# Layer norm's high parts made in two halves, and a setup bias formed in three PSUM banks in place of four

**Profile.** How to read it: one execution, slowest core, us unless ns; L and a number is a source line. 1 busy time by engine, 2 the same in 40 slices (tenths; PEclk the granted TensorE clock), 3 DMA queues, 4 the chain that set the end, 5 groups by cost and what they waited for, 6 DMA issues and landing times.

```text
span 418.2 us, 9814 instructions
## 1 busy us (share of the span) xinstructions
PE 401.8 (96%) x3828; PEld 301.1 (72%) x3828; DVE 314.2 (75%) x806; ACT 210.3 (50%) x404; POOL 160.8 (38%) x162
## 2 busy tenths in 40 slices
PE   7999998999999999999999999999999998999992
PEld 4455547999558999974899999468999953444671
DVE  6886887997786686795776588596668777478884
ACT  5444644633684431249634032892231267896385
POOL 1007845372652732155364212644522261000374
PEclk9999999999999999999999999999999999999997
DMA  6420000003054000111700003070000005700067
GB/s 188 108 46 2 1 0 2 3 2 101 0 114 90 2 2 2 57 48 41 160 0 0 0 0 100 0 200 1 0 0 0 1 0 207 297 0 0 2 195 208
DMA packets 35913, 22.79 MB, mean 54 GB/s; under 512 B 17311, under 2 KB 34350, under 8 KB 34862
## 3 DMA queue, kind: packets, MB, share of 16 engines
q1 hardware_dynamic: 35460, 22.23, 18.9%
q10 hardware_dynamic: 426, 0.20, 0.2%
HBM read 9.84 MB, written 8.39 MB: 44 GB/s over the span
## 4 chain that ended last, share of the span: by engine, by line
PE 77%; DVE 12%; ACT 6%; POOL 2%; issue 2%; DVEq 0%; POOLq 0%; ACTq 0%
PE banks L1424 19%; PE banks L1426 19%; PE banks L1425 19%; PE banks L1824 7%; DVE s L1128 4%; PE banks L1778 3%; DVE stats L1231 2%; PE banks L1838 2%; ACT s L802 2%; PE banks L1783 2%; ACT feats L863 1%; PE banks L1830 1%; ACT z_all L817 1%; DVE mv L1236 1%; POOL rstd L556 1%
## 5 line engine op out<-in xcount | busy, mean ns | idle before, releaser
L1424 PE MATMUL banks<-coef,feats 128*128 128x128 f16 x576 | 97.2, 219 | 1.3 <-DVE scratch L1078 1.3
L1425 PE MATMUL banks<-coef,feats 128*128 128x128 f16 x576 | 97.2, 219 | 0.0
L1426 PE MATMUL banks<-coef,feats 128*128 128x128 f16 x576 | 97.2, 219 | 0.0
L587 POOL TENSOR_TENSOR s_x<-s,s_x 128x512 f16<-128x512 f32 x24 | 30.8, 1282 | 74.9 <-ACT s_x L771 51.8
L1424 PEld LDWEIGHTS banks<-coef,feats 128*128 128x128 f16 x576 | 56.4, 98 | 1.7 <-DVE scratch L1078 1.4
L1425 PEld LDWEIGHTS banks<-coef,feats 128*128 128x128 f16 x576 | 56.4, 98 | 0.1
L1426 PEld LDWEIGHTS banks<-coef,feats 128*128 128x128 f16 x576 | 56.4, 98 | 0.0
L802 ACT ACTIVATE s<-s,shift,rstd 128x128 f32<-128x128 f32 x64 | 26.3, 482 | 42.9 <-POOL shift L558 42.9
L1128 DVE SCALAR_TENSOR_TENSOR s<-banks,s 128x512 f32<-128x512 f32 x64 | 42.1, 687 | 7.6 <-PE banks L1426 6.2
L605 POOL TENSOR_TENSOR feats<-x_all,feats 128x512 f16<-128x512 f32 x24 | 27.6, 1160 | 31.6 <-ACT feats L757 31.1
L771 ACT ACTIVATE s_x<-s 128x512 f16<-128x512 f32 x24 | 15.0, 625 | 43.9 <-DVE s L1128 37.7
(11 more groups left out here) (269 smaller groups left out, 1072.1 us busy)
## 6 DMA issues: line engine op xcount, KB each, us to landing
s<-in_x SPq DMA_DIRECT2D x16, 256.0 KB, 3.6
x_kept<-s_x SPq DMA_DIRECT2D x4, 1024.0 KB, 4.5
x_all<-x_kept SPq DMA_DIRECT2D x4, 1024.0 KB, 8.6
out<-feats SPq DMA_DIRECT2D x15, 256.0 KB, 2.8
z_all<-in_adj SPq DMA_DIRECT2D x4, 256.0 KB, 3.5
z_all<-in_L_gnn_W SPq DMA_DIRECT2D x2, 128.0 KB, 3.8
out<-feats ACTq DMA_DIRECT2D x1, 128.0 KB, 3.1
out<-feats SPq DMA_DIRECT2D x1, 128.0 KB, 3.5
```

Of the source, the lines that this page charges most:

```text
L587: pool.tensor_tensor(split_block(q, 1), blocks[q], split_block(q, 0), ALU.subtract).then_inc(b_lo, 1)
L1424: pe.matmul(dst, sta[0], mov[0], start=first, stop=False)
L1425: pe.matmul(dst, sta[0], mov[1], start=False, stop=False)
L1426: return pe.matmul(dst, sta[1], mov[0], start=False, stop=last)
```

**Old kernel.**

| what | value |
|---|---|
| time, median of 3 runs | 421.35 us (420.01 to 421.43) |
| time of the profiled execution | 420.42 us |
| its span | 418.2 us |
| TensorE busy (matmul) | 401.8 us, 96% |
| VectorE busy | 314.2 us, 75% |
| ScalarE busy | 210.3 us, 50% |
| GpSimd busy | 160.8 us, 38% |
| chain that ended last | TensorE 77%, VectorE 12%, ScalarE 6%, GpSimd 2%, issue 2% |
| granted TensorE clock, mean | 0.993 of full speed |

**Computes.**

```python
x = _layernorm(x + _L0_gnn_ref(x, adj, ...))   # 8 Euler steps of a linear graph ODE
x = _layernorm(x + _L1_gnn_ref(x, adj, ...))   # A_hat @ x, linear, batch norm, relu, linear, batch norm

def euler_step(h, _):                          # inside _L0_gnn_ref
    ax = jnp.einsum('nm,bmd->bnd', adj_mx, h)
    f = alph * 0.5 * (ax - h) + h @ w_eff - h + x0
    return (h + dt * f, None)
```

**Patch.** Two things are changed. In the layer norm, ScalarE no longer scales four rows and then makes the high part of the whole block; it scales two rows (one batch each), makes the high part of this half, and does the same with the other two. `x1_hi` counts halves now: TensorE waits for the half of the batch that it takes next, and GpSimd's `x1_low` for both. In the setup, the matmul of `bias_3` into bank 5 is gone; each of `bias_0` to `bias_2` gets a second matmul of 128 columns behind its own 384, which forms one third of the fourth tile's bias, and ScalarE copies that third out with one more activation per bank. The wait for `l3_whole` ahead of `bias_3` is gone with it.

```diff
-            + list(zip([f"bias_{t}" for t in range(T)], (7, 3, 1, 5))))
+            + list(zip([f"bias_{t}" for t in range(T - 1)], (7, 3, 1))))
...
             def x1_low(n, q, nth):
-                pool.wait_ge(x1_hi, nth + 1)
+                pool.wait_ge(x1_hi, 2 * nth + 2)
...
-            for t in range(T):
+            for t in range(T - 1):
                 act.wait_ge(matmuls_done, U[f"bias_{t}"] + 1)
+                act.activation(bias[:, t, T - 1, :], room(f"bias_{t}")[:, K3 * D:(K3 + 1) * D], ACT.Copy,
+                               scale=1.0 / T_SCALE if t else 1.0)
...
-                    for r in range(GB):
-                        row = h_block[q][:, r * D:(r + 1) * D]
-                        ins = act.activation(row, row, ACT.Identity, scale=rstd[:, n, r:r + 1],
-                                             bias=shift[:, n, r:r + 1])
-                    ins.then_inc(x1_ready, 1)
-                    act.wait_ge(x1_ready, g * T + (n + 1))
-                    act.activation(split_block(q, 0), h_block[q], ACT.Copy).then_inc(x1_hi, 1)
+                    for c in range(2):
+                        part = slice(c * 2 * D, (c + 1) * 2 * D)
+                        for r in (2 * c, 2 * c + 1):
+                            row = h_block[q][:, r * D:(r + 1) * D]
+                            ins = act.activation(row, row, ACT.Identity, scale=rstd[:, n, r:r + 1],
+                                                 bias=shift[:, n, r:r + 1])
+                        ins.then_inc(x1_ready, 1)
+                        act.wait_ge(x1_ready, g * (2 * T) + (2 * n + c + 1))
+                        act.activation(split_block(q, 0)[:, part], h_block[q][:, part], ACT.Copy).then_inc(x1_hi, 1)
...
-            for t in range(T):
+            for t in range(T - 1):
                 dve.wait_ge(bias_out, t + 1)
                 dve.memset(scratch[:, 4 + t:5 + t], 0.0).then_inc(bank_read, 1)
...
-            for t in range(T):
+
+            for t in range(T - 1):
                 free(f"bias_{t}")
-                if t == T - 1:
-
-                    pe.wait_ge(l3_whole, T - 1)
                 pe.matmul(room(f"bias_{t}", K3 * D), u_rows[0:STACK, t * P:(t + 1) * P], g_rows[0:STACK, :],
-                          start=True, stop=True).then_inc(matmuls_done, 1)
+                          start=True, stop=False)
+                pe.matmul(room(f"bias_{t}")[:, K3 * D:(K3 + 1) * D], u_rows[0:STACK, (T - 1) * P:T * P],
+                          g_rows[0:STACK, t * D:(t + 1) * D], start=False, stop=True).then_inc(matmuls_done, 1)
...
-                        pe.wait_ge(x1_hi, nth)
                         for b in bs:
+                            pe.wait_ge(x1_hi, 2 * nth + (b % 2 - 1))
```

**Predicted.** TensorE, 96% busy, was taken to bound the kernel where both parts act. Bias 1.9 us plus layer norm 1.4 us made 3.3 us off 421.35, so 418.1 us, range 416.6 to 420.3.

**After the run.** Change in run time: -0.64%.

The changed kernel takes 418.16 us in the median of 6 runs (416.87 to 418.39), against 420.03 us (419.97 to 421.43) for the kernel before on the same chip. The ratio over all runs is 0.9936, with a 95% interval of 0.9922 to 0.9951: 2.7 us faster, between 2.1 and 3.3. The two medians lie only 1.9 us apart, because of the six runs before four stand near 420.0 us and two near 421.4.

A forecast was written before the change was run, and what follows sets the result against it.

The forecast's parts named there:

- The bias, forecast 1.9 us: End of setup: dropping the fourth bias bank removes two TensorE waits, 2.1 us, booked as 1.9 us.
- two waits of TensorE: End of setup: 0.8 us ahead of the fourth bias matmul, 1.3 us before the first group's second block; both go.
- VectorE lagging behind TensorE: First block: VectorE must form the bias step before reading it and lags somewhat; 1.9 us booked of 2.1.
- The halves, forecast 1.4 us: Layer norm: high part in halves saves 0.2 us in the first group and 0.4 in each of three others.
- the right gap: Second group's layer norm: TensorE loses 0.45 us before the next high matmuls; the first half, about 1 us earlier, closes it.
- the second half and the low part behind it: Layer norm: both come an estimated 0.2 us later by the copy's fixed cost, capping the first group's gain at 0.2 us.
- The strongest way to the other side, 422.5 us: Low parts 0.2 us later in all sixteen blocks make TensorE wait, VectorE's lag eats the bias gain: costs some 3 us.

The follow-up runs named there:

- the first four experiments: Against the kernel before (420.51 us): bias alone 418.18, halves alone 420.09, only bias_3 moved to bank 2 419.22; changed kernel, halves for block 12 only, 418.14.

**Why the time came out as forecast, and which terms were off.**

**The outcome and its cause.** The kernel got 0.64% faster (ratio 0.9936, 0.9922 to 0.9951; 0.9925, 0.991 to 0.994, in a second measurement), against 0.8% forecast. That the time itself, 418.16 us, lies on the 418.1 forecast is luck in two ways: the forecast took 3.3 us off 421.35, the median of three runs, where six runs of that kernel have their median at 420.03 and the gain is 2.7; and its two terms were off in opposite directions. The main cause is the setup's bias: with the fourth node tile's bias formed in the banks of the other three, TensorE loses two waits at the end of the setup and is 2.46 us ahead from there to the end in the trace of that part alone, 0.04 us of it from before the bias. With that part alone the kernel ran at a ratio of 0.9943, 2.4 us faster. The layer norm in halves alone gave 0.9985, 0.6 us. The two leads in the traces add to 2.46 + 0.62 = 3.1 us; in the changed kernel's own trace the bias and the halves together give 3.0.

**The bias, forecast 1.9 us, measured 2.4.** The prediction read two waits of TensorE, 0.8 us for ScalarE's copy of a power's tile and 1.3 us for VectorE's release of bank 5, and held that both hang on the fourth bank alone. That was right. Moving the fourth bias matmul from bank 5 to bank 2, and nothing else, took the second wait away and made the kernel 1.3 us faster (ratio 0.997), with 1.42 us in the trace. The term was small for two reasons. The waits are idle times between modelled ends, and the starts of the matmuls give 1.0 and 1.4 us instead. And 0.2 us was taken off for VectorE lagging behind TensorE; it did lag, forming the bias step at 67.03 us with the bias alone and at 67.04 before, but no matmul waited for it, and the lead stayed whole through the first layer norm.

**The halves, forecast 1.4 us, measured 0.57 to 0.62.** This is the step that failed. The prediction found the right gap: TensorE stood 0.43 us ahead of the high matmuls of the third block (12) in the second group, and this gap closed in all four groups, 1.64 us together. It named the second half and the low part behind it as 0.2 us later, let this cap the gain in the first group alone, at 0.2 us, and booked 0.4 in each of the three others. Two new waits took 1.07 us back. Ahead of the same block's low matmuls TensorE waits 0.1 us for GpSimd's low part in every group. And in the products `z` it waits 0.29, 0.20 and 0.20 us in the first three groups for the third aggregate's low part: a block made in halves takes ScalarE two copies of 0.42 us in place of one of 0.63, so its next job, the next input's high part, comes later, VectorE's low part of that input after it, and the third aggregate behind both. The prediction followed ScalarE to the end of the layer norm, and not to what it does next.

The timeline shows that lateness. Kernel before, the start of ScalarE's next input and of VectorE's third aggregate, second group:

```profile
193.36 2.00 ACT L678 ACTIVATE x_nodes<-s 128x1024 f16<-128x1024 f32 x2
```

```profile
196.72 1.28 DVE L1117 SCALAR_TENSOR_TENSOR feats<-banks,feats 128x512 f16<-128x512 f32 x2
```

Kernel after:

```profile
192.19 2.00 ACT L678 ACTIVATE x_nodes<-s 128x1024 f16<-128x1024 f32 x2
```

```profile
195.56 1.28 DVE L1121 SCALAR_TENSOR_TENSOR feats<-banks,feats 128x512 f16<-128x512 f32 x2
```

Both are 1.16 to 1.17 us earlier, while TensorE entered this layer norm 1.40 us earlier: 0.24 us was lost on the way. That the halves cost it is shown by the kernel with the halves alone: TensorE enters this layer norm at the same moment as before, 184.36 us, and both jobs start 0.22 us later than before. The lateness isn't the whole of the wait, though. In the kernel before, the third aggregate was through at 197.41 us (one of the two in its row takes 0.69) and its matmul came at 197.83, 0.42 us later; with the halves alone 0.05 us is enough (197.63 to 197.68), so there were 0.37 us to spare. With the halves alone the aggregate is 0.22 us late and TensorE, by what it gained in the layer norm, 0.35 us early: 0.57 together, 0.20 more than was to spare, and 0.20 is the wait. By this sum the second group has its wait from both, and neither alone would have made one; no run has the one without the other.

ScalarE's price for the cut agrees with the Trainium skill ("ScalarE: Activation LUTs", What ACT_TABLE_LOAD costs): 186 ns and 0.833 ns per element for an activation with immediate scale and bias gives an estimate of 0.40 us for 256 elements and 0.61 for 512; the rows here read 0.42 and 0.63.

With halves for the third block only, the wait in `z` went, but TensorE waited 0.29 us for the fourth block's whole high part in each group, and 0.13 us of the gain was left. The early start that the third block's halves give is kept only because the fourth comes in halves too.

**The strongest way to the other side, 422.5 us.** It needed the later low parts as a wait in all sixteen blocks and VectorE's lag to eat the bias. The first came in four blocks with 0.1 us each, the second not at all. How 422.5 comes out of its parts the prediction doesn't say: 0.2 us in sixteen blocks and the 1.9 us of the bias, added to its own 418.1, give 423.2.

**What blurs the time.** The two profiled executions differ by 1.9 us in span, not 3, because the changed kernel's was 1.0 us slow in the setup's first transposes: six matmuls between 7 and 8 us where the kernel before had twelve. The change doesn't force this: the kernel with the bias alone had eleven there in one profile and six in another. Whether it makes it more frequent isn't shown. The 23 runs of the kernel before beside the first four experiments spread from 419.89 to 421.36 us. The fastest runs, 416.78 after and 419.86 before on one chip, differ by 3.08 us, about what the traces add to.

**What to carry to other kernels.**

Ask of every PSUM bank which later work needs it next: a small result in a bank that is wanted at once can hold TensorE longer than it takes to compute, and moving it to a bank wanted later, or into spare columns of one already in use, costs next to nothing. When a block is made in halves so that its reader can start early, follow the maker past the block as well: its added fixed cost delays its next job, and the reader, now early, meets whatever it used to arrive behind. Setting two traces side by side matmul by matmul shows where a lead is won and given back to a tenth of a microsecond, when the times themselves spread by more than the effect.

**What the runs showed of the hardware.**

The setup's first transposes on TensorE begin 0.21 us apart in all eight profiles, at 6.12 us, and go over to 0.11 us apart somewhere between 6.5 us (the kernel before) and 8.7 us (the changed kernel). One and the same program, the kernel with the bias alone, did so at 6.5 us in one profile and at 8.6 in the other. This is worth 0 to 1.0 us. Twice the distance is what the lower of the clock's two levels would give, but the granted clock reads 1.00 over this stretch, so the rows don't say it. The Trainium skill ("TensorE: Matmul & The Clock Gate", Part 1: The HAM clock gate) says that the number of matmuls at the lower clock after a start differs from run to run of one kernel; the two profiles of the kernel with the bias alone, eleven matmuls and six in the same microsecond, agree with that as far as the pace goes.
